# A decoder kernel on eight cores: the causal mask written in 32x32 tiles, quantising in two passes, new orders

## What was changed

The causal mask of a unit is no longer one matmul of 128x128 weights but four of 32x32, one for each block of 32 rows. The first unit of a pair takes the tiles of row block r and column block r; the second takes row block r and column block r+1, from a second copy of the mask whose rows are rolled by 32. Quantising has two ScalarE passes in place of three: scale and add the large number, then subtract it with the relu. `w_o1` is prepared in the last stage: its matmuls follow the second lane's first `h`, its scaling stands on VectorE ahead of the first lane's `x3`, and the warm-up matmuls are two and not six, and behind it. All orders (`ORDER`, `HELD`, `CORDER`) are new.

```diff
 # pe_front_attention
                         if t == "s":
-                            mm(score_bank(it, s, t, at)[:, :], ident_bf[:, :], causal_qk[:, :].unsqueeze(1).broadcast_to([P, HU, P]), start=True, stop=False)
+                            for r in range(P // QR):
+                                held, out = slice(QR * r, QR * (r + 1)), QR * ((r + at % 2) % (P // QR))
+                                mm(score_bank(it, s, t, at)[out:out + QR, :], ident_bf[held, held], causal_qk[held, at % 2, :].unsqueeze(1).broadcast_to([QR, HU, P]),
+                                   start=True, stop=False)
 # the host's constants
-        "causal_qk": np.where(future, BIG, 0.0).astype(bf16),
+        "causal_qk": np.stack([np.roll(np.where(future, BIG, 0.0), -QR * k, axis=0) for k in range(2)], axis=1).astype(bf16),
 # between the layers, TensorE
-                for p in range(NP):
-                    last = mm(banks[:, 6 + p // 4, p % 4 * P:(p % 4 + 1) * P], w_o1_t[:, p * P:(p + 1) * P], center[:, :], start=True, stop=True)
-                last.then_inc(w_turned, 1)
...
-                            if s == 1:
-                                pe.wait_ge(w_scaled, 2)
 # ScalarE
-                    act.activation(n.xr[:, :], x2_all[:, first:first + GROUP, :].rearrange("p b c -> p (b c)"), ACT.Relu, scale=q_in[:, 3:4])\
-                        .then_inc(qh.act[s], qh.AC.step(s, "xr"))
-                    act.wait_ge(qh.act[s], qh.AC.upto(it, "xr"))
-                    act.activation(n.xr[:, :], n.xr[:, :], ACT.Identity, bias=round_up[:, 0:1]).then_inc(qh.act[s], qh.AC.step(s, "up"))
+                    act.activation(n.xr[:, :], x2_all[:, first:first + GROUP, :].rearrange("p b c -> p (b c)"), ACT.Identity,
+                                   scale=q_in[:, 3:4], bias=round_up[:, 0:1]).then_inc(qh.act[s], qh.AC.step(s, "up"))
                     act.wait_ge(qh.act[s], qh.AC.upto(it, "up"))
-                    act.activation(group_ints(it, s), n.xr[:, :], ACT.Identity, bias=round_down[:, 0:1]).then_inc(qh.act[s], qh.AC.step(s, "xq"))
+                    act.activation(group_ints(it, s), n.xr[:, :], ACT.Relu, bias=round_down[:, 0:1]).then_inc(qh.act[s], qh.AC.step(s, "xq"))
 # VectorE
-                dve.wait_ge(w_turned, 3)
-                for i in range(2):
-                    some = slice(NP // 2 * i, NP // 2 * (i + 1))
-                    dve.tensor_tensor(w_o1[:, some, :], banks[:, 6 + i, :].rearrange("p (a c) -> p a c", c=P),
-                                      rms_w[:, some].unsqueeze(2).broadcast_to([P, NP // 2, P]), ALU.mult).then_inc(w_scaled, 1)
 # the last stage, TensorE, behind "h" and ahead of "lna"
-        CFIRST = 6
+        CFIRST = 2
+                        if (it, s) == (0, LANES - 1):
+                            for p in range(NP):
+                                last = mm(b[p // 4][:, p % 4 * P:(p % 4 + 1) * P], w_o1_t[:, p * P:(p + 1) * P], center[:, :], start=True, stop=True)
+                            last.then_inc(w_turned, 1)
+                            keep_warm(b[2], CFIRST)
...
+                        if (it, s) == (0, LANES - 1):
+                            pe.wait_ge(w_scaled, 2)
...
-                keep_warm(lane[0].bank[1], CFIRST)
 # VectorE, ahead of "x3"
+                        if (it, s) == (0, 0):
+                            dve.wait_ge(w_turned, 3)
+                            for i in range(2):
+                                some = slice(NP // 2 * i, NP // 2 * (i + 1))
+                                dve.tensor_tensor(w_o1[:, some, :], lane[LANES - 1].bank[i][:, :].rearrange("p (a c) -> p a c", c=P),
+                                                  rms_w[:, some].unsqueeze(2).broadcast_to([P, NP // 2, P]), ALU.mult).then_inc(w_scaled, 1)
 # ORDER (pool, pe, act, dve), HELD (lane, bank) and CORDER (pe, act, dve): most digits differ; as an example
 HELD = {
     "bank": (
-        "012010021102210201120012021102210021012201210021102210021102210021102210021210021102120012201120"
+        "012010201120012201120012021102120012021102120012021102120012021102210021012201120012201120012210"
```

More of the change, by code:

```diff
@@ L121 @@
     "pool": (
-        "0120231000214311220030311143224420040303300111441112220400233232331134144222440400333000114141412212"
-        "0033223021133134424244004230300011431411224120022233301133341442242440003300130114411124202022302331"
-        "3131443422442400033000131144114221200220333213131344422424004030300311144114100011103241"
+        "0120142300021312120030313114224440020303300141144122112003320223131133444224244003030103011441142122"
+        "0023323021131334424244004023300301141411122420002223313131344344222440003300301114411412202020223331"
@@ L125 @@
+        "1334431422244400033030110141422114220023023311313434424242400033300110414111400011142301"
     ),
     "pe": (
[L127 to L135, removed]
@@ L136 @@
-        "2141310421034214012420140421210324020332124230210123021432010320133012133403124421320313421431243413"
-        "2442102430434034130203414202024003430430104104341304101403103101441401201141001410314010210131014101"
-        "04011301402111011411"
+        "0120210300001421100220032112000101010100101120100120130212010120223023123310102140102303121331204324"
+        "4323204432101432134213441323142404340310342234003412210204200323403120011430443024310314303130140341"
+        "1420120213214012041410221422041012340241331233402110432132031203102130324132044132132213044321014434"
@@ new lines @@
+        "4122342404301432304234003241200400323402310204304114034310231430213001431413421302210120124410421420"
+        "2120410124023210323104031032142012304302331123134320344212443121431240134421324342403123402402341200"
+        "2431320043003241300411404430114032301132011443031410241021023041022013412340104142042230413324212101"
+        "2331202330233102104231303413214301223104423124343240124213404034134203414032420204300324301020230411"
+        "0423044113230411304114302412230141230412401310422021420104102423212041332010420331021323013312403144"
@@ L139 @@
+        "2302344311231241324103124413234240431234020323412400324024204302310341010204304110430343013130413420"
+        "1401232101201421403142140241402210432012343102423320121032010232304113104233423103122313014432413413"
+        "2441232043414004320432403420140230043034010430410143011403101024141401011014014101423100314014311141"
+        "00121140310101010111"
     ),
     "act": (
-        "0120021201300101012300011030010112201000431221100122200331201104233421021402332434032211001443123234"
@@ L142 @@
[L142 to L146, removed]
@@ L147 @@
-        "4110243302121042343232402113144031023123440143322143320012412040234312000234140313440213103404311320"
-        "1404221433004121241003432234120120011423043210102330431242134010223413432120413434003314212020413434"
-        "0010443110443030110440110140102410310114111000123140311041021411"
+        "0120012203100120021213000110001013210010032410101222330211001140243321102402343420321203101443123234"
+        "4041330140332212410201423234010210414303244323031300414230122101430410342210104142321433214114023034"
@@ new lines @@
+        "0120122334103201213440223104413012234404332400332124100142334020210434131403420321320134403201212103"
+        "4410042213401012232410303104211402304324112033432044211312244031023243441032120043212334110043243120"
+        "0414014430323112023440011421300220013434123034014214304122123340114203321021230430312144301202213043"
+        "4322013144030414331224201043342002012341041423432021130404231231021403414300223104101422432101403230"
+        "4110243312021430423432111322401403103223441403322102034311420242043321104020413204433031130404321031"
@@ L150 @@
+        "2210414030413422014103412241023342040112302321104023343210123241030413431212304434002433214021401433"
+        "0041043011443010104401101010432414101031411104211023041101031101"
     ),
     "dve": (
-        "0021012001001130011300021100220012112003211203341102432230141232434020124341332210433040331240120343"
-        "4021043411234430200411324001321240014211203410123312140304232211042323144201243043322410343002133241"
-        "0304430214403113424102100421340231024001224130102324103130411234322113422304420124341033224014233003"
@@ L155 @@
[L155 to L158, removed]
+        "0021021001200110201310200130010021210132031132041142032231412024340232104343132240334100231320140443"
@@ new lines @@
+        "1302442031341042030112440012321040321241103013142341210332412201430232144120243043321240334002313041"
+        "0244330421430113244021001424310022134002312110403211032340141234322101432424312204431033224043231001"
+        "3234104043341420110442311024003421002103043243101122304114233210413023212103432120442032313442013432"
+        "4100323104032440314240112344201300143241022013400213421104021310423311402322314132424013210240343322"
```

(24 more changed lines are left out.)

## The program it belongs to

```python
x = layernorm(x + L0_attn(x))            # min-GRU scan, causal attention (16 heads of 8), gated FFN
x = layernorm(x + L0_xattn(x, ctx))      # 16 heads, 128 keys, key mask
x = layernorm(x + L0_ffn(x))             # activations quantised to uint8 by the largest value of ALL of x
x = layernorm(x + L1_attn(x))            # short convolutions, gated delta rule in chunks of 64
x = layernorm(x + L1_xattn(x, ctx))
x = layernorm(x + L1_ffn(x))             # spiking steps

# the causal attention of L0_attn, S = W = 128
scores = q @ k.T / sqrt(8)
scores = where(key <= query, scores, finfo.min)
out = softmax(scores) @ v

# the quantised FFN
s = max(max(x), 1e-8) / 255
xq = clip(round(x / s), 0, 255)
h = relu(xq @ w1q + b1q)                 # then quantised again by max(h)
```

## Baseline

| what | us |
|---|---|
| median of 3 runs | 913.36 |
| profiled execution, its own time | 915.01 |
| its span (slowest core, core 0) | 913.2 |
| spans of the eight cores | 909.0 to 913.2 |
| TensorE busy, matmuls (share of the span) | 857.6 (94%) |
| VectorE busy | 673.6 (74%) |
| ScalarE busy | 571.1 (63%) |
| GpSimd busy | 217.1 (24%) |

### Profiler output for the unedited kernel

The page is one execution under the profiler, slowest core; times in us unless marked ns, Lnnn a source line. Parts: engine busy times, 40 slices in busy tenths (PEclk is TensorE's granted clock), DMA queues, the critical chain, the costliest instruction groups (busy, mean ns, idle before and its releaser), DMA issues. The chain is left out here.

```text
span 913.2 us, 24421 instructions; the slowest of 8 cores (909.0 to 913.2 us)
## 1 busy us (share of the span) xinstructions
PE 857.6 (94%) x10203; PEld 623.0 (68%) x10203; DVE 673.6 (74%) x1353; ACT 571.1 (63%) x1461; POOL 217.1 (24%) x460
## 2 busy tenths in 40 slices
PE   5999999999999999999999999998659999999887
PEld 4667777777777677777777777776425767667564
DVE  1679989888888888887888877996677364746635
ACT  5456676767776677766767667665647635646333
POOL 5212342222232233222223223220100312021200
PEclk9999999999999999999999999999879999999999
DMA  4800000000000000000000000000000000000000
GB/s 115 224 7 7 12 8 7 8 6 7 14 8 6 8 8 12 7 8 8 7 12 9 8 6 5 2 1 1 6 0 2 4 6 6 4 6 3 3 3 6
DMA packets 21582, 13.26 MB, mean 15 GB/s; under 512 B 9440, under 2 KB 19744, under 8 KB 21472
## 3 DMA queue, kind: packets, MB, share of 16 engines
q1 hardware_dynamic: 21472, 11.70, 4.9%
HBM read 11.43 MB, written 0.26 MB: 13 GB/s over the span
## 5 line engine op out<-in xcount | busy, mean ns | idle before, releaser
L520 DVE TENSOR_REDUCE m_front<-banks 128x4 f32<-128x512 f32 x256 | 174.8, 683 | 33.5 <-PE banks L451 24.1
L500 ACT ACTIVATE PT_front<-banks 128x512 f32<-128x512 f32 x256 | 147.9, 594 | 57.2 <-PE banks L464 55.9
L522 DVE TENSOR_TENSOR zels_front<-banks,m_front 128x512 f32<-128x512 f32 x256 | 177.0, 691 | 8.8
L464 PE MATMUL banks<-ident,zels_front 128*128 128x128 f32 x1024 | 154.4, 278 | 2.5 <-DVE zels_front L522 2.2
L464 PEld LDWEIGHTS banks<-ident,zels_front 128*128 128x128 f32 x1024 | 116.2, 142 | 43.2 <-DVE zels_front L522 20.5
L451 PE MATMUL banks<-Kbd_front,qT_front 32*128 32x512 f32 x512 | 138.2, 641 | 1.5 <-ACT V_front L495 0.7
L687 ACT ACTIVATE rstd_front<-banks,eps 128x128 f32<-128x128 f32 x160 | 58.4, 365 | 30.6 <-PE banks L832 8.8
L1283 POOL TENSOR_TENSOR PT<-zels,unit 128x512 f32<-128x512 f32 x24 | 30.9, 1286 | 186.4 <-ACT zels L1646 167.7
L473 PE MATMUL banks<-PT_front,V_front 128*32 128x128 f32 x2048 | 69.8, 276 | 0.6 <-ACT PT_front L500 0.6
L473 PEld LDWEIGHTS banks<-PT_front,V_front 128*32 128x32 f32 x2048 | 51.6, 109 | 15.3 <-ACT PT_front L500 5.8
L451 PEld LDWEIGHTS banks<-Kbd_front,qT_front 32*128 32x128 f32 x512 | 38.1, 184 | 31.6 <-issue 21.0
(11 more groups left out here) (311 smaller groups left out, 1790.0 us busy)
## 6 DMA issues: line engine op xcount, KB each, us to landing
x_front<-in_xT_dram SPq DMA_DIRECT2D x32, 64.0 KB, 2.7
ctxT_front<-in_ctxT_dram SPq DMA_DIRECT2D x32, 48.0 KB, 1.7
mask_u_front<-in_key_mask_dram SPq DMA_DIRECT2D x32, 16.0 KB, 3.1
x_all<-in_w_r_dram SPq DMA_DIRECT2D x2, 256.0 KB, 8.2
w_q<-in_w_q_dram SPq DMA_DIRECT2D x1, 512.0 KB, 4.4
w_k<-in_w_k_dram SPq DMA_DIRECT2D x1, 512.0 KB, 5.9
w_v<-in_w_v_dram SPq DMA_DIRECT2D x1, 512.0 KB, 6.9
w_o_t<-in_w_o_t_dram SPq DMA_DIRECT2D x1, 512.0 KB, 7.7
```

The source lines that it names most:

```text
L464: last = xp(score_bank(it, s, t, at)[:, j * P:(j + 1) * P], n.zels[:, at % 2, j * P:(j + 1) * P], ident[:, :])
L500: act.activation(n.PT[:, unit_at(s, u), :], score_bank(it, s, t, u)[:, :], ACT.Exp, scale=-1.0).then_inc(ph.act[s], ph.AC.step(s, f"{t}PT{ ...
L520: dve.tensor_reduce(top, scores, AX_X, ALU.min).then_inc(ph.dve[s], ph.DV.step(s, f"{t}max{u}"))
L522: dve.tensor_tensor(n.zels[:, u % 2, :].rearrange("p (h k) -> p h k", h=HU), scores, top.unsqueeze(2).broadcast_to([P, HU, P]), ALU.subtra ...
```

## Measured

Change in run time: -1.2%.

The changed kernel takes 903.93 us (median of 4 runs, 903.34 to 904.03) against 913.85 us before (4 runs, 912.46 to 920.24); the ratio is 0.9877 with a 95% interval of 0.9830 to 0.9923. Some executions of any of these kernels run slower, with some of the cores at a lower granted clock, and the times and ratios in this document leave them out. In the profiled executions the slowest core's span fell from 913.2 to 902.2 us, the median core's from 910.6 to 897.7 us.

The account below looks back on a forecast made before the run. The prediction took TensorE to bound 60 to 600 us and VectorE's eight reductions the stretch between the layers; 913.4 less 8 (mask), 1.5 (between layers) and 1 (new orders) gave about 903 us, range 893 to 915.

Parts of the forecast that it names:

- 8 us from the mask: First layer's causal mask: tiling cuts a pair from about 0.43 to 0.31 us, saving about 8 us over 64 pairs.
- 1.5 from the stretch between the layers: Between the layers: earlier start of VectorE's eight reductions and a vanished gap, counted as 1.5 us at most.
- 1 from the new orders: New orders: counted as 1 us, since TensorE hardly waits in the first layer.
- The overlap: Tiled mask in the first layer: two units on eight different tiles stream together, about 0.31 us with the shape switch.
- 1.1 us from one ScalarE pass less and from `w_o1`'s scaling leaving VectorE: Between the layers: without a 0.72 us pass and 1.29 us scaling ahead, VectorE's reductions start about 1.1 us earlier.
- 0.33 us from a gap: Between the layers, bound by VectorE's eight reductions: a gap of 0.33 us also goes.

## Afterwards

### Why the prediction was right in its time and wrong in its sum

**The time.** I forecast 903 us (893 to 915); measured were 903.93 us, from 913.85 before. The terms behind it were 8 us from the mask, 1.5 from the stretch between the layers and 1 from the new orders. The mask gave next to nothing in the old orders and at most about 3 us in the new ones (an estimate: 2.2 us for 50 of the 64 pairs), and the new orders gave 4.7 us in the first layer's front part and 5.9 in the last stage, each by itself. The errors cancelled: that the sum came so near is luck. In what follows the front is all that stands ahead of the first reduction between the layers, the middle goes from there to the first activation of `h`, and the last stage from there to the end. Where I speak of 200 units, they are the 37th to the 237th of the front's 256 units of four heads, which the eight cores of a kernel reproduce to 0.3 us.

**The main cause.** The new orders brought most of the gain. In the kernel before, with nothing but the new front orders, the time fell from 914.74 to 910.00 us (ratio 0.9952, 0.9937 to 0.9967); with nothing but the last stage's new orders it fell to 908.89 us (0.9933, 0.9914 to 0.9953). The tiled mask alone gave 914.65 us (0.9998, 0.9989 to 1.0007), nothing that can be measured in the whole kernel, and taking it out of the changed kernel cost about 1.5 us (905.38 against 903.93 us, not clear of the noise) and 2.2 us over the 200 units. In the front, three quarters of the orders' gain come from score matmuls of two lanes that run at once on different rows of the array. Of the 12.9 us by which the median core got faster, the front's orders give 3.9 (front's end 644.3 us in place of 648.2), the last stage's orders 5.3, the middle 2.0, and the tiles 1.4 (642.9 in place of 644.3).

**The step "a pair of masks costs 0.43 us, tiled 0.31, times 64 is 8 us" failed.** The overlap was foreseen rightly: eight tiles lie in 0.41 to 0.46 us, and mask start to next start fell from 0.52 to 0.34 us. What I took too lightly is the switch. Before, the mask had the same tile shape as most matmuls ahead of it, and the switch came only behind it. Tiled, it has a shape of its own, so the engine changes shape ahead of it as well: four transposes take 0.53 us in place of 0.44 in front of a mask. Where scores follow, 0.10 us of the gain is left; where 128*128 matmuls follow, none was seen. With the mask tiled and nothing else changed, the masks in the 200 units of core 3 took 6.8 us less, the groups right ahead of them 4.5 more and those right behind them 1.6 more. The 200 units in the middle of the front, with 50 pairs, gained 0.9 us by the tiles in the old orders and 2.2 us in the new ones, which more often put the mask beside work that changes the shape anyway. The trace of before had the price: four score records take 0.96 us to the next start and eight on the same rows 1.82, so four are worth 0.86 and the 0.10 beyond is the switch. The rule of the Trainium skill (TensorEngine Tiling (Array Packing), Key Properties), that a change of mode drains the engine, fits this 0.1 us.

**The step "the new orders are 1 us, since TensorE hardly waits in the first layer" failed.** TensorE was busy 537.3 of 540 us, and I read busy as full. It was not: the score matmuls use 32 of 128 rows, and how many of them run at once depends on the neighbour in the order. Two lanes' pairs on four different row tiles take 0.98 us for eight records, two on the same rows 1.82. Before, 5 of 12 such meetings were of the short kind, with the new orders 11 of 19. When all lanes were put on the same rows, with the work unchanged, none was short, and the new front orders' gain over 200 units shrank from 4.1 us to 1.0; in the whole kernel none showed (921.09 us with the new orders against 918.87 with the old). So three quarters of it come from sharing the array.

**The last stage was left out of the sum.** The prediction has no term for its orders, though TensorE is busy 84 to 96% there. With its new orders alone it fell from 233.4 to 228.1 us. Of this I know that the orders did it and that `w_o1`'s move did not hurt (227.8 us in the changed kernel). On core 3, 4.1 of 4.7 us are TensorE's busy time and not waits; which meetings of matmuls paid, I can't say.

**The middle: right in size, wrong in its reasons.** I expected 1.1 us from one ScalarE pass less and from `w_o1`'s scaling leaving VectorE, and 0.33 us from a gap. The middle fell from 28.9 to 26.9 us, but from its start to the first of the eight reductions of `h` only from 5.84 to 5.73 us (medians of the eight cores). The 0.33 us gap among the reductions did go on the slowest core, but in the median they took 17.8 us before and 17.7 after. What the pass gave, TensorE took back. These are the windows right before the first of these reductions, before (core 0) and after (core 4); columns: window and length us, busy time and instructions of PE, PEld, DVE, ACT, POOL, granted clock, DMA share, GB/s.

```profile
655.20:656.30 1.10, 1.02 (x4) 0.32 (x4) 1.01 (x2) 1.07 (x2) 0.00 (x0) 1.00 0.00 0
```

```profile
649.40:651.00 1.60, 1.53 (x4) 0.55 (x4) 0.00 (x0) 0.98 (x3) 0.00 (x0) 0.50 0.00 0
```

Before, `w_o1`'s matmuls (3.33 us) ran right ahead of the first four matmuls of the quantised values, and these ran at 2.4 GHz on this core and four others (granted clock 1.00): 1.02 us. On the other three the clock was 0.69 to 0.82 over them. With `w_o1` moved away TensorE had waited 2.91 us, and they ran at 1.2 GHz on all eight cores: here from 649.0 to 651.0, about 1.9 us, as the values are ready at 648.95 and one of the four is missing from the trace; on core 0 all four show, in 1.87 us. That other matmuls in the same place would give back the 0.9 us is argued from these rows; it wasn't tried. The 2 us came from the middle's end instead, which I had set at nothing. Before, six warm-up matmuls at 1.2 GHz stood ahead of `h`; the change put `h` first. Cores 0 and 4 again, before and after:

```profile
676.56 2.77 PE L371 MATMUL banks<-w_q,ident_bf 128*128 128x512 bf16 x6
...
679.12 1.06 PE L1372 MATMUL banks<-xq_own,w_q 128*128 128x128 bf16 x8
...
679.86 0.46 ACT L1667 ACTIVATE zels<-banks,bias_1h,s_1h 128x128 f32<-128x128 f32 x1 [9.88 <-PE banks L1372]
```

```profile
670.72 1.06 PE L1363 MATMUL banks<-xq_own,w_q 128*128 128x128 bf16 x8
...
671.94 0.23 DVE L1992 TENSOR_SCALAR bias_1h<-bias,q_hid 128x4 f32<-128x4 f32 x1
...
672.20 0.46 ACT L1664 ACTIVATE zels<-banks,bias_1h,s_1h 128x128 f32<-128x128 f32 x1 [8.76 <-DVE bias_1h L1992]
```

Before, the first activation waited for `h` behind the warm-ups; after, it waits for VectorE's scale only. From the end of the eight reductions to the activation it is 3.36 us in place of 5.17, in the median of the cores. No run changed the warm-ups alone, so this cause is read from the two timelines.

**Why 10 us and not 13.** The stages' gains add up to 5.3 + 2.0 + 5.6 = 12.9 us, and so much did the median core gain, but the slowest gained 11.0 in the profiled executions and 9.9 in the medians of runs. The cores lie further apart after the change (894.4 to 902.2 us in the profiled execution, 909.0 to 913.2 before), and the two slowest are those whose granted clock was lowest in the first 60 us, 0.89 against 0.94 to 1.00. Cores 0 and 4 of the changed kernel:

```profile
0.00:60.00 60.00, 45.70 (x378) 32.90 (x379) 33.68 (x67) 32.72 (x81) 20.59 (x56) 0.94 0.51 132
```

```profile
0.00:60.00 60.00, 46.41 (x338) 33.57 (x338) 31.66 (x64) 31.62 (x79) 20.66 (x56) 0.89 0.50 132
```

They reach the 37th unit at 111.9 and 114.2 us and need the same 472.3 and 472.2 us from there over the next 200. Of the 4.5 us that core 4 takes more than the median core, 2.3 are there at the 37th unit, and 2.2 come in the last stage (230.0 against 227.8 us). Why it starts late stays open: in the kernel before, the core that reached the 37th unit last (115.3 us) had a clock of 1.00 in the first 60 us. The slowest cores of the other runs of the changed kernel again have the lowest mean clock (about 902 us at 0.971 to 0.973), but there are no traces of them.

### What to carry to other kernels

A busy engine isn't a full one: where matmuls use part of the rows or columns, ask of each who stands beside it, on which tiles, and count the meetings; here two lanes' pairs of score matmuls side by side take 0.98 us on different rows and 1.82 on the same ones, 0.84 us each time. Before a matmul is cut into tiles to overlap with its twin, count the changes of tile shape around it, here at 0.1 us each, and place it beside work of a split shape. And when a change bundles a mechanism with a new order, price the order by itself, for a time that comes out as forecast says nothing on which of them paid: here the tiles, forecast at 8 us, gave at most 3, and the orders, forecast at 1, gave most of the gain.

### What the runs showed of the hardware

- Eight bf16 matmuls of 32x32 weights and 512 columns, on eight different tiles (two in each block of rows and two in each block of columns, four tiles to each of two PSUM banks), lie in 0.41 to 0.46 us with 0.385 for one: all stream together, though the four tiles of one unit are row tiles that write the same bank, each its own 32 partitions.
- Score matmuls of two lanes in f32, 32 rows by 512 columns, take 0.98 us for eight records on four different row tiles and 1.82 us on two.
- A change of tile shape costs 0.09 to 0.10 us between 128*128 and the split shapes 128*32, 32*128 and 32*32, as read ahead of the mask and behind the scores; between 96*128 and 128*128 it costs nothing (0.11 us from start to next start, as among 128*128 alone).
- The Trainium skill (TensorE: Matmul & The Clock Gate, Part 3: Packing small matmuls) says that matmuls at different tile positions run concurrently; the 0.46 and 0.98 us above agree.
- The cores of one program reproduce a TensorE-bound stretch of 472 us to 0.1 us; the differences between them arise in the first 110 us, at the front's end and in the last stage.
